# Mixture-of-experts stage: each expert's weights fetched once, tokens stationary in the matrix products

## The chip, the cores and the metric

One core of one Trainium2 chip. The time is device microseconds (us) from launch to end; lower is better. All data are float32.

## The reference, cut to what matters

A two-layer tower on 8 images of 257 tokens of width 256. Each layer ends with a mixture of experts: layer 0 has 15 experts and every token goes to 3, layer 1 has 32 and every token goes to 4. One expert has an up product of 256 to 512 values, a gate, and a down product of 256 to 256:

```
# layer 0
h = einsum('td,efd->etf', xt, fc1_w) + fc1_b[:, None, :]
xh, g = h[..., :F], h[..., F:]
a = gelu(g) * xh * geglu_mult[:, None, :]
yexp = einsum('etf,edf->etd', a, fc2_w) + fc2_b[:, None, :]
y = einsum('etd,te->td', yexp, comb)        # comb: the weights of the chosen experts
# layer 1, with h from w1 and b1
glu = minimum(h_even, 7); lin = clip(h_odd, -7, 7)
a = glu * sigmoid(1.702 * glu) * (lin + 1)
```

## The kernel before

The program runs phase after phase, with a barrier between them. A layer's mixture of experts (`moe_layer`) is an input phase, `routing_phase`, `experts_phase` and an adding phase. Routing sorts the (token, expert) pairs by expert into tiles of 128 slots, no tile holding two experts. There is a fixed number of tiles, M = 64 in layer 0 and 96 in layer 1; `te` holds each tile's expert, `idcols` its token ids, `wcols` its routing weights.

`experts_phase` does the tiles in order, with work spread over the engines' own queues and semaphores as the only links:

- SP: per tile, it reads the tile's expert number into a register (L1250) and starts one DMA of that expert's up weights, down weights and bias columns, 771 KB, into one of four buffers `w` (L1251); tile t waits for the down product of tile t-4.
- POOL: step t issues an indirect DMA that gathers tile t's tokens (L1265), then one that adds the result of tile t-7 into a sum in DRAM (the scatter, L1273). Gather t waits for the transposes of tile t-4 (four buffers `xg`); scatter t waits for the landing of scatter t-2, since the two sums take turns.
- PE: per tile two transposes of the tokens (L1291), 16 matrix passes for the gate half and the linear half of the up product (L1302; weights stationary, 128 token columns moving), and the down product of the tile before (L1311, tokens stationary, 256 columns moving). A float32 product of one call shows as two MATMUL records, a transpose as one. The order is: transposes t+1, up t, down t-1, in a loop of four tiles.
- ACT: copies the transposed tokens from PSUM (L1336), applies the gate's function (L1343, L1346), and copies the result times the routing weight (L1353). L1353 waits for the scatter of four tiles before.
- DVE: adds the bias, which is a column here, clips, and multiplies gate and linear half (L1380 to L1400).

The middle values come out of the up product with features on partitions, so that they feed the down product as they are.

Of the kernel before, what the change touches and what calls it, by code (L numbers as in the profile page):

```python
# [12 lines left out]
D = 256  # L13
P = 128
# [22 lines left out]
F = 256  # L37
# [956 lines left out]
def routing_phase(nc, h, ident, m, lg, comb, te, idcols, wcols):  # L994
# [6 lines left out]
    with Phase(nc, f"rt{m.n}") as ph:  # L1001
# [66 lines left out]
        def _(dve):  # L1068
# [138 lines left out]
def experts_phase(nc, ident, m, te, idcols, wcols):  # L1207
# [5 lines left out]
    R = 4  # L1213
    NI = M // R
    WC = KC * 2 * F + KC * D + 6
    with Phase(nc, f"ex{m.n}") as ph:
        sb, sem = ph.sb, ph.sem
        w = [sb(f"w{r}", [P, WC]) for r in range(R)]
        xg = [sb(f"xg{r}", [ETILE, D]) for r in range(R)]
        y = [sb(f"y{r}", [ETILE, D]) for r in range(R)]  # L1220
        xT = [sb(f"xT{q}", [P, KC, ETILE]) for q in range(2)]
        g = [sb(f"g{q}", [P, KC, ETILE]) for q in range(2)]
        li = [sb(f"li{q}", [P, KC, ETILE]) for q in range(2)]
        mid = [sb(f"mid{q}", [P, KC, ETILE]) for q in range(2)]
        glu = [sb(f"glu{q}", [P, KC, ETILE]) for q in range(2)] if not m.first else None
        px, pg, pl, py = ([ph.ps(f"{n}{q}") for q in range(2)] for n in ("px", "pg", "pl", "py"))
        w_in, x_in, y_out = ([sem(f"{n}{r}") for r in range(R)] for n in ("w_in", "x_in", "y_out"))
        g_ps, l_ps, li_ready = (sem(n) for n in ("g_ps", "l_ps", "li_ready"))
        xt_ps, xt_ready, g_ready, mid_ready, y_ps, y_ready, own_v = (sem(n) for n in (
            "xt_ps", "xt_ready", "g_ready", "mid_ready", "y_ps", "y_ready", "own_v"))  # L1230
        glu_ready = sem("glu_ready")
        block = ph.block()

        def up(r, c, f):
            return w[r][:, c * 2 * F + f * P:c * 2 * F + (f + 1) * P]

        def down(r, f):
            o = KC * 2 * F + f * D
            return w[r][:, o:o + D]

        def col(r, n):
            o = KC * 2 * F + KC * D + n
            return w[r][:, o:o + 1]

        @block.sync
        def _(sp):
            def load(i, r):
                t = R * i + r
# [4 lines left out]
            for r in range(R):  # L1253
                load(0, r)
            with sp.Fori(1, NI) as i:
                for r in range(R):
                    load(i, r)

        @block.gpsimd
        def _(pool):  # L1260
            LAG = 7

            def gather(t):
                free(pool, xt_ps, t - 3)
                nc.gpsimd.indirect_dma_start(xg[t % R][:], None, m.table,  # L1265
                                             bass.IndirectOffsetOnAxis(idcols[:, t:t + 1], 0)).then_inc(x_in[t % R], 16)

            def scatter(t):

                pool.wait_ge(y_ready, t + 1)  # L1270
                if t >= 2:
                    pool.wait_ge(y_out[(t - 2) % R], 16 * ((t - 2) // R + 1))
                nc.gpsimd.indirect_dma_start(m.sums[t % 2], bass.IndirectOffsetOnAxis(idcols[:, t:t + 1], 0), y[t % R][:], None,  # L1273
                                             compute_op=ALU.add).then_inc(y_out[t % R], 16)
# [6 lines left out]
            for r in range(R):  # L1281
                pool.wait_ge(y_out[r], 16 * NI)

        @block.tensor
        def _(pe):
            def transposes(i, r):
                t, q = R * i + r, r % 2
                pe.wait_ge(x_in[r], 16 * i + 16)
                free(pe, xt_ready, t - 1)
                for c in range(KC):  # L1290
                    last = nc.tensor.transpose(px[q][:, 0, c * P:(c + 1) * P], xg[r][:, c * P:(c + 1) * P], ident[:])  # L1291
                last.then_inc(xt_ps, 1)

            def up_products(i, r):
                t, q = R * i + r, r % 2
                pe.wait_ge(w_in[r], 16 * i + 16)
                pe.wait_ge(xt_ready, t + 1)
                free(pe, mid_ready, t - 1)
                for banks, f0, done in ((pg, KC, g_ps), (pl, 0, l_ps)):
                    for f in range(KC):  # L1300
                        for c in range(KC):
                            last = nc.tensor.matmul(banks[q][:, 0, f * P:(f + 1) * P], up(r, c, f0 + f), xT[q][:, c],  # L1302
                                                    start=c == 0, stop=c == KC - 1)
                    last.then_inc(done, 1)

            def down_products(i, r):
                t, q = R * i + r, r % 2
                pe.wait_ge(mid_ready, t + 1)
                free(pe, y_ready, t - 1)
                for f in range(KC):  # L1310
                    last = nc.tensor.matmul(py[q][:, 0, 0:D], mid[q][:, f], down(r, f), start=f == 0, stop=f == KC - 1)  # L1311
                last.then_inc(y_ps, 1)

            def four_tiles(i, first=False, last=False):
                for r in range(R):
                    if not (last and r == R - 1):
                        transposes(*((i, r + 1) if r < R - 1 else (i + 1, 0)))
                    up_products(i, r)
                    if not (first and r == 0):
                        down_products(*((i, r - 1) if r > 0 else (i - 1, R - 1)))  # L1320

            transposes(0, 0)
            four_tiles(0, first=True)
            with pe.Fori(1, NI - 1) as i:
                four_tiles(i)
            four_tiles(NI - 1, last=True)
            down_products(NI - 1, R - 1)

        @block.scalar
        def _(act):  # L1330
            A_ = nc.scalar.activation

            def copy_x(i, r):
                t, q = R * i + r, r % 2
# [3 lines left out]
            def gates(i, r):  # L1338
                t, q = R * i + r, r % 2
                if m.first:  # L1340
                    act.wait_ge(g_ps, t + 1)
                    for f in range(KC):
                        last = A_(g[q][:, f], pg[q][:, 0, f * P:(f + 1) * P], ACT.Gelu, bias=col(r, KC + f))  # L1343
                else:
                    act.wait_ge(glu_ready, t + 1)
                    last = A_(g[q][:], glu[q][:], ACT.Gelu_apprx_sigmoid)  # L1346
                last.then_inc(g_ready, 1)

            def copy_y(i, r):
                t, q = R * i + r, r % 2  # L1350
                act.wait_ge(y_ps, t + 1)
                free(act, y_out[r], 16 * i)
                A_(y[r][:], py[q][:, 0, 0:D], ACT.Copy, scale=wcols[:, t:t + 1]).then_inc(y_ready, 1)  # L1353

            def four_tiles(i, first=False, last=False):
                for r in range(R):
                    if not (last and r == R - 1):
                        copy_x(*((i, r + 1) if r < R - 1 else (i + 1, 0)))
                    gates(i, r)
                    if not (first and r == 0):  # L1360
                        copy_y(*((i, r - 1) if r > 0 else (i - 1, R - 1)))

            copy_x(0, 0)
            four_tiles(0, first=True)
            for i in range(1, NI - 1):
                four_tiles(i)
            four_tiles(NI - 1, last=True)
            copy_y(NI - 1, R - 1)

        @block.vector  # L1370
        def _(dve):
            V = nc.vector
            own = Own(dve, own_v)
            with own.loop(NI, R) as i:
                for r in range(R):
                    t, q = R * i + r, r % 2
                    if m.first:
                        dve.wait_ge(l_ps, t + 1)
                        for f in range(KC):
                            last = V.tensor_scalar(li[q][:, f], pl[q][:, 0, f * P:(f + 1) * P], col(r, f),  # L1380
                                                   col(r, 2 * KC + f), ALU.add, ALU.mult)
                        own(last)
                        dve.wait_ge(g_ready, t + 1)
                        V.tensor_tensor(mid[q][:], li[q][:], g[q][:], ALU.mult).then_inc(mid_ready, 1)
                    else:

                        dve.wait_ge(g_ps, t + 1)
# [944 lines left out]
```

## Time and profile before

| | |
|---|---|
| median of 3 runs (lowest, highest) | 2013.81 us (2013.12, 2019.54) |
| profiled execution: span from first to last instruction | 2016.1 us |
| expert stage of layer 0: first gather to last scatter | 548.0 to about 791 us |
| expert stage of layer 1: first gather to last scatter | 1620.5 to about 1981 us |
| tiles in the two stages | 64 and 96 |

No other time of the profiled execution is given than its span; it lies 2.3 us above the median. Busy time is what an engine spent on instructions; the timeline gives start, duration, engine, line, operation, and in brackets the idle time before with what ended it. A wait for several semaphores is put down to the one that came last by the profile, which can be the wrong one.

### The profile page before, as it was taken

The page shows a single profiled execution, that of the slowest core. Times are in us where ns is not written, and L with a number is a line of the kernel's source. Part 1 is how long each engine was busy: PE and PEld are TensorE (multiplying, and loading weights), DVE is VectorE, ACT ScalarE, POOL GpSimd, SP SyncE. Part 2 cuts the span into 40 slices and gives each one's busy share as a digit, 9 for nine tenths or more (in the row PEclk, how much of TensorE's full clock was granted, in tenths as well). Part 3 has the DMA queues.
Part 4 walks back from the last instruction along what each step waited for, and adds up shares of the span by engine and source line. Part 5 has one row for each costly group of instructions (what it writes and reads, how often), then busy time and mean ns, then how long its engine had stood idle before and what let it go on. Part 6 is the DMA issues. An engine that isn't in the chain of part 4 may idle for free. (4 is left out here: it accounts for less than half of the span.)

```text
span 2016.1 us, 37284 instructions
## 1 busy us (share of the span) xinstructions
PE 1409.8 (70%) x13394; PEld 1164.9 (58%) x13394; DVE 1054.2 (52%) x3354; ACT 628.4 (31%) x1582; POOL 691.5 (34%) x621
## 2 busy tenths in 40 slices
PE   0536986983888884661975446999843478888885
PEld 0536764763687773441865334777743468777773
DVE  8973344329133331641369953777446745555554
ACT  0001332112243332110577533666321333322221
POOL 6530000004266776300710020201110657766762
PEclk9995897995599997775988867999855789999996
DMA  1000001001199996333036584545003079999995
GB/s 46 1 1 22 1 1 43 21 28 82 34 289 301 291 287 159 98 102 98 25 119 274 250 297 144 180 139 174 1 15 134 0 234 308 306 282 278 295 283 145
DMA packets 144407, 291.80 MB, mean 145 GB/s; under 512 B 28088, under 2 KB 113796, under 8 KB 141716
## 3 DMA queue, kind: packets, MB, share of 16 engines
q1 hardware_dynamic: 104852, 243.75, 34.8%
q0 software_dynamic: 39424, 46.31, 11.2%
q8 instruction: 81, 1.33, 0.3%
q14 instruction: 50, 0.41, 0.1%
HBM read 209.85 MB, written 80.05 MB: 144 GB/s over the span
## 5 line engine op out<-in xcount | busy, mean ns | idle before, releaser
L1273 POOL DMA_INDIRECT moe_sum<-ex_y,moe_idcols x160 | 255.1, 1594 | 127.7 <-ACT ex_y L1353 84.5
L1759 PE MATMUL bi_ps<-bi_pos,bi_spread 64*32 64x128 f32 x4128 | 140.4, 291 | 90.8 <-ACT bi_spread L1769 48.3
L1302 PE MATMUL ex_pg<-ex_xT,ex_w 128*128 128x128 f32 x1280 | 179.7, 284 | 26.3 <-DMA ex_w<-in_m_w 20.2
L1265 POOL DMA_INDIRECT ex_xg<-moe_rows,moe_idcols x160 | 159.0, 994 | 103.9 <-issue 72.1
L1759 PEld LDWEIGHTS bi_ps<-bi_pos,bi_spread 64*32 64x32 f32 x4128 | 120.6, 116 | 110.8 <-ACT bi_spread L1769 58.5
L1302 PEld LDWEIGHTS ex_pg<-ex_xT,ex_w 128*128 128x128 f32 x1280 | 157.0, 193 | 45.5 <-issue 27.4
L1353 ACT ACTIVATE ex_y<-ex_py,moe_wcols 128x256 f32<-128x256 f32 x160 | 75.8, 474 | 321.4 <-DMA moe_sum<-ex_y,moe_idcols 278.7
L1302 PE MATMUL ex_pl<-ex_xT,ex_w 128*128 128x128 f32 x1280 | 171.2, 277 | 0.0
L1311 PE MATMUL ex_py<-ex_w,ex_mid 128*128 128x256 f32 x640 | 165.4, 381 | 1.0 <-DVE ex_mid L1400 0.6
L1302 PEld LDWEIGHTS ex_pl<-ex_xT,ex_w 128*128 128x128 f32 x1280 | 158.0, 194 | 0.0
L2188 ACT ACTIVATE a_pr<-a_sc,a_nm 128x257 f32<-128x257 f32 x256 | 115.6, 500 | 102.2 <-DVE a_nm L2144 102.1
L417 PE MATMUL s_ps<-s_x,s_q 64*64 64x32 f32 x1024 | 66.4, 311 | 105.8 <-DVEq L365 104.4
L2144 DVE CUSTOM_DVE_ANT_0 a_sc<-a_pss,a_bt 128x257 f32<-128x257 f32 x256 | 93.7, 422 | 67.6 <-DMA a_bt<-attn_bias 39.1
L417 PEld LDWEIGHTS s_ps<-s_x,s_q 64*64 64x64 f32 x1024 | 65.9, 221 | 106.4 <-DVEq L365 104.5
L1804 DVE TENSOR_TENSOR bi_T<-bi_Ct,bi_Dt 128x18 f32<-128x18 f32 (+21 forms) x784 | 116.0, 239 | 0.5
L1311 PEld LDWEIGHTS ex_py<-ex_w,ex_mid 128*128 128x128 f32 x640 | 109.9, 192 | 10.2 <-DVE ex_mid L1400 1.0
L1291 PE MATMUL ex_px<-ident,ex_xg 128*128 128x128 f32 x320 | 65.8, 288 | 64.8 <-DMA ex_xg<-moe_rows,moe_idcols 63.9
L1380 DVE TENSOR_SCALAR ex_li<-ex_pl,ex_w 128x128 f32<-128x128 f32 x128 | 46.7, 406 | 121.1 <-PE ex_pl L1302 119.7
L1389 DVE TENSOR_SCALAR ex_glu<-ex_pg,ex_w 128x128 f32<-128x128 f32 x192 | 58.5, 347 | 77.5 <-PE ex_pg L1302 77.5
L1291 PEld LDWEIGHTS ex_px<-ident,ex_xg 128*128 128x128 f32 x320 | 39.7, 143 | 100.7 <-DMA ex_xg<-moe_rows,moe_idcols 55.7
L1058 POOL MEMSET rt_ones<- 86x86 f32 (+1 forms) x2 | 0.4, 188 | 281.2 <-POOLq L102 281.2
L2034 PE MATMUL a_pss<-a_km,a_qb 32*128 32x257 f32 x512 | 52.3, 446 | 57.0 <-POOL a_km L1974 32.3
(354 smaller groups left out, 2828.8 us busy)
## 6 DMA issues: line engine op xcount, KB each, us to landing
ex_w<-in_m_w SPq DMA_DIRECT2D x160, 771.0 KB, 6.2
a_bt<-attn_bias SPq DMA_DIRECT2D x64, 516.0 KB, 6.0
attn_bias<-bi_T SPq DMA_DIRECT2D x14, 2322.0 KB, 7.9
moe_sum<-rt_zero SPq DMA_DIRECT2D x4, 2304.0 KB, 9.5
pj_yg<-moe_sum POOLq DMA_DIRECT2D x16, 258.0 KB, 10.2
out_yg<-moe_sum SPq DMA_DIRECT2D x16, 256.0 KB, 3.9
ex_xg<-moe_rows,moe_idcols POOLq DMA_INDIRECT x160, 5.5
moe_sum<-ex_y,moe_idcols POOLq DMA_INDIRECT x160, 6.2
```

Source lines behind the costliest of these rows:

```text
L417: last = nc.tensor.matmul(ps[(g + half) % 4][0:NB, 0, NA * B * hl:NA * B * (hl + 1)], q[rows, part, :, h0 + hl], x[rows, part, :, :, h0 + hl],
L1265: nc.gpsimd.indirect_dma_start(xg[t % R][:], None, m.table, bass.IndirectOffsetOnAxis(idcols[:, t:t + 1], 0)).then_inc(x_in[t % R], 16)
L1273: nc.gpsimd.indirect_dma_start(m.sums[t % 2], bass.IndirectOffsetOnAxis(idcols[:, t:t + 1], 0), y[t % R][:], None, compute_op=ALU.add).the ...
L1291: last = nc.tensor.transpose(px[q][:, 0, c * P:(c + 1) * P], xg[r][:, c * P:(c + 1) * P], ident[:])
L1302: last = nc.tensor.matmul(banks[q][:, 0, f * P:(f + 1) * P], up(r, c, f0 + f), xT[q][:, c], start=c == 0, stop=c == KC - 1)
L1311: last = nc.tensor.matmul(py[q][:, 0, 0:D], mid[q][:, f], down(r, f), start=f == 0, stop=f == KC - 1)
L1353: A_(y[r][:], py[q][:, 0, 0:D], ACT.Copy, scale=wcols[:, t:t + 1]).then_inc(y_ready, 1)
L1389: last = V.tensor_scalar(glu[q][:, f], pg[q][:, 0, f * P:(f + 1) * P], col(r, KC + f), LIMIT, ALU.add, ALU.min)
L1759: last = nc.tensor.matmul(ps[s % 4][g * MB:(g + 1) * MB, i // 3, (i % 3) * NBK:(i % 3 + 1) * NBK], spread[s % 2][rw, c, i], pos[rw, table, ...
L1804: return V.tensor_tensor(bass.AP(Tc, to, [[CMAX * SP, P], *tv]), bass.AP(Cc, ci, [[CMAX * NBK, P], *cv]), bass.AP(Dt, di, [[SP * NBK, P], ...
L2144: V.tensor_tensor_reduce(out=sc[n % 2][:, r], in0=pss[r][:, 0, 0:S], in1=bt[t % 2][:, head(g, r), 0:S], scale=-SCALE, scalar=3e38, op0=ALU ...
L2188: A_(pr[t % 2][:, head(g, r)], sc[n % 2][:, r], ACT.Exp, bias=nm[n % 2][:, r:r + 1], scale=-1.0).then_inc(p_ready, 1)
```

## The change

The weights now stay on chip: SP fetches each expert's weights (`w`, 769 KB in layer 0, 768 KB in layer 1) and its bias row spread over 128 partitions (`bias`, 256 KB) once, in expert order, into a ring of R = 15 or 16 places. It starts expert e, then waits for expert e-1 and counts it in `w_ready`. From the 17th expert of layer 1 on it first waits until the last tile of expert e-16 is done (`ends`, which routing now writes). PE and DVE read four experts' numbers at a time into registers and address the ring by them; the loops are written out. The up product has the tokens stationary and 512 weight columns moving, so that its result has tokens on partitions; the bias is added as a row, and the middle values are transposed on PE (`mid_transposes`) and copied back (`copy_mid`: on DVE in layer 0 with the multiplier, on ACT in layer 1). The down product now is two tiles behind the up product. POOL's code keeps its order and its waits. The lines below are the diff, cut; the sizes in `layout` change with it.

```diff
@@ routing_phase
             own(V.tensor_copy(te[:], tef[:]))
+            own(V.tensor_copy(ends[:], end[0:1]))
@@ experts_phase
-    R = 4
+    X = 4
+    R = min(E, 16)
+        w, bias = sb("w", [P, R, WC]), sb("bias", [P, R, 2 * F])
+        def load_experts(eng, t):
+            _, values = nc.values_load_multi_w_load_instructions(te[0:1, t:t + 4], engines=[eng.engine], min_val=0, max_val=E - 1)
+            return values
+        def slot(v):
+            return v if E <= R else v & (R - 1)
+        def part(tile, v, o, n):
+            return tile[:, bass.ds(slot(v), 1), o:o + n].rearrange("p o n -> p (o n)")
@@ sync
-                free(sp, y_ps, t - 3)
-                e = sp.value_load(te[0:1, bass.ds(t, 1)], min_val=0, max_val=E - 1)
-                sp.dma_start(w[r][:], m.A["w"][bass.ds(e, 1)].rearrange("o p n -> (o p) n")).then_inc(w_in[r], 16)
+            def landed(e):
+                sp.wait_ge(w_in[e % R], 32 * (e // R + 1))
+                sp.sem_inc(w_ready, 1)
+            for e in range(E):
+                if e >= R:
+                    gone = sp.value_load(ends[0:1, e - R:e - R + 1], min_val=0, max_val=M)
+                    sp.wait_ge(done, gone + 1)
+                sp.dma_start(w[:, e % R], m.A["w"][e]).then_inc(w_in[e % R], 16)
+                sp.dma_start(bias[:, e % R], m.A["b1"][e:e + 1].to_broadcast([P, 2 * F])).then_inc(w_in[e % R], 16)
+                if e:
+                    landed(e - 1)
+            landed(E - 1)
@@ tensor
-                pe.wait_ge(w_in[r], 16 * i + 16)
                 pe.wait_ge(xt_ready, t + 1)
-                for banks, f0, done in ((pg, KC, g_ps), (pl, 0, l_ps)):
-                    for f in range(KC):
-                        for c in range(KC):
-                            last = nc.tensor.matmul(banks[q][:, 0, f * P:(f + 1) * P], up(r, c, f0 + f), xT[q][:, c],
+                free(pe, hb_ready, t - 1)
+                pe.wait_ge(w_ready, experts[t] + 1)
+                for c in range(KC):
+                    last = nc.tensor.matmul(pu[q][:, 0], xT[q][:, c], part(w, experts[t], c * 2 * F, 2 * F),
+            def mid_transposes(t):
+                pe.wait_ge(mid_ready, t + 1)
+                for f in range(KC):
+                    last = nc.tensor.transpose(pm[q][:, 0, f * P:(f + 1) * P], mid[q][:, f * P:(f + 1) * P], ident[:])
+            for t in range(M + 2):
+                if t < M and t % 4 == 0:
+                    for n, v in enumerate(load_experts(pe, t)):
+                        experts[t + n] = v
+                if t + 1 < M:
+                    transposes(t + 1)
+                if t < M:
+                    up_products(t)
+                if 1 <= t <= M:
+                    mid_transposes(t - 1)
+                if t >= 2:
+                    down_products(t - 2)
@@ scalar, per step t: copy_x(t + 1), gates(t), in layer 1 copy_mid(t - 1), copy_y(t - 2)
+                    A_(g[q][:], hb[q][:, F:2 * F], ACT.Gelu).then_inc(g_ready, 1)
+                A_(midT[q][:], pm[q][:, 0, 0:F].rearrange("p (c t) -> p c t", c=KC), ACT.Copy).then_inc(mt_ready, 1)
@@ vector, per step t: load_experts every fourth t, biased(t), product(t), in layer 0 copy_mid(t - 1)
+                V.tensor_tensor(hb[q][:], pu[q][:, 0], part(bias, experts[t], 0, 2 * F), ALU.add).then_inc(hb_ready, 1)
+                if not m.first:
+                    V.tensor_scalar(hb[q][:, F:2 * F], hb[q][:, F:2 * F], LIMIT, None, ALU.min).then_inc(glu_ready, 1)
+                    V.tensor_scalar(hb[q][:, 0:F], hb[q][:, 0:F], -LIMIT, LIMIT, ALU.max, ALU.min).then_inc(li_ready, 1)
+                    last = V.tensor_tensor(mid[q][:], hb[q][:, 0:F], g[q][:], ALU.mult)                      # layer 0
+                    last = V.scalar_tensor_tensor(mid[q][:], hb[q][:, 0:F], 1.0, g[q][:], ALU.add, ALU.mult)  # layer 1
+                for f in range(KC):
+                    last = V.tensor_scalar(midT[q][:, f], pm[q][:, 0, f * P:(f + 1) * P],
+                                           part(w, experts[t], KC * 2 * F + KC * D + f, 1), None, ALU.mult)
```

## Rows read from the trace of the kernel before

**Rows 1.** The page: busy share of each engine, and DMA busy share in 40 slices.

```profile
PE 1409.8 (70%) x13394; PEld 1164.9 (58%) x13394; DVE 1054.2 (52%) x3354; ACT 628.4 (31%) x1582; POOL 691.5 (34%) x621
...
DMA  1000001001199996333036584545003079999995
```

**Rows 2.** Windows, eighth gather to last: length, PE, PEld, DVE, ACT, POOL busy, clock, DMA share.

```profile
563.54:770.42 206.88, 179.66 (x1289) 159.63 (x1288) 67.05 (x174) 75.59 (x232) 144.68 (x113) 0.99 0.98 294
1635.84:1958.09 322.25, 282.32 (x1995) 244.18 (x1994) 177.62 (x543) 97.99 (x270) 228.70 (x176) 1.00 0.98 292
```

**Rows 3.** DMA queues: packets, MB, share of sixteen engines over the span.

```profile
q1 hardware_dynamic: 104852, 243.75, 34.8%
q0 software_dynamic: 39424, 46.31, 11.2%
```

**Rows 4.** DMA issues: count, KB each, median us from issue to landing.

```profile
ex_w<-in_m_w SPq DMA_DIRECT2D x160, 771.0 KB, 6.2
...
ex_xg<-moe_rows,moe_idcols POOLq DMA_INDIRECT x160, 5.5
moe_sum<-ex_y,moe_idcols POOLq DMA_INDIRECT x160, 6.2
```

**Rows 5.** Timeline of POOL in the stage of layer 0.

```profile
563.54 0.94 POOL L1265 DMA_INDIRECT ex_xg<-moe_rows,moe_idcols  x1 [1.93 <-PE ex_px L1291]
...
566.72 0.99 POOL L1265 DMA_INDIRECT ex_xg<-moe_rows,moe_idcols  x1 [0.30 <-issue]
568.02 1.57 POOL L1273 DMA_INDIRECT moe_sum<-ex_y,moe_idcols  x1 [0.30 <-issue]
569.89 0.99 POOL L1265 DMA_INDIRECT ex_xg<-moe_rows,moe_idcols  x1 [0.30 <-issue]
...
587.81 1.58 POOL L1273 DMA_INDIRECT moe_sum<-ex_y,moe_idcols  x1 [2.59 <-DMA moe_sum<-ex_y,moe_idcols]
```

**Rows 6.** Timeline of PE: one tile, from its transposes to the next ones.

```profile
562.89 0.38 PE L1291 MATMUL ex_px<-ident,ex_xg 128*128 128x128 f32 x2
563.11 1.06 PE L1302 MATMUL ex_pg<-ex_xT,ex_w 128*128 128x128 f32 x8
...
564.89 1.03 PE L1311 MATMUL ex_py<-ex_w,ex_mid 128*128 128x256 f32 x4
565.76 0.38 PE L1291 MATMUL ex_px<-ident,ex_xg 128*128 128x128 f32 x2
```

**Rows 7.** Instructions of L1250, the read of a tile's expert: ns min/median/max.

```profile
L1250 SPq FUSED_REGOPS  x312: 37/152/178, 547.7 to 1959.5; - x156
L1250 SPq TENSOR_LOAD <-moe_te x160: 262/269/702, 547.2 to 1959.2; - x160
```

**Rows 8.** PE's sequencer at the loop's branch, and PE's transposes behind that branch.

```profile
L1324 PEldq COMPARE_BRANCH  x1: 231/231/231, 580.0 to 580.0; - x1
...
582.24 0.38 PE L1291 MATMUL ex_px<-ident,ex_xg 128*128 128x128 f32 x2
```

**Rows 9.** Vector and scalar instructions of the nearest shapes: ns min/median/max, or mean.

```profile
L990 DVE TENSOR_TENSOR h<-rt_pb,h x12: 686/687/687, 526.7 to 545.5; 86x512 f32<-86x512 f32 x12
L1380 DVE TENSOR_SCALAR ex_li<-ex_pl,ex_w x128: 401/408/413, 560.2 to 781.1; 128x128 f32<-128x128 f32 x128
L1397 DVE TENSOR_SCALAR ex_li<-ex_li x96: 293/294/636, 1633.2 to 1971.3; 128x256 f32<-128x256 f32 x96
L1400 DVE TENSOR_TENSOR ex_mid<-ex_li,ex_g x96: 424/426/497, 1633.5 to 1971.6; 128x256 f32<-128x256 f32 x96
L1346 ACT ACTIVATE ex_g<-ex_glu 128x256 f32<-128x256 f32 x96 | 40.0, 416 | 38.2 <-DVE ex_glu L1389 38.2
```

**Rows 10.** Scatters: those of layers 0 and 1, and landing at layer 0's end.

```profile
L1273 POOL DMA_INDIRECT moe_sum<-ex_y,moe_idcols x64: 1549/1586/1794, 564.8 to 789.4; - x64
...
L1273 POOL DMA_INDIRECT moe_sum<-ex_y,moe_idcols x96: 1560/1586/1776, 1637.1 to 1979.1; - x96
...
DMA to landing us min/median/max: 3.7/3.8/3.8
```

More of the change, by code:

```diff
@@ L1221, in experts_phase @@
         xT = [sb(f"xT{q}", [P, KC, ETILE]) for q in range(2)]
[L1222 to L1227, printed above, removed]
@@ L1280, in _, with transposes @@
                     scatter(t - LAG)
-            for r in range(R):
-                pool.wait_ge(y_out[r], 16 * NI)
+            for r in range(X):
+                pool.wait_ge(y_out[r], 16 * (M // X))
         @block.tensor
         def _(pe):
-            def transposes(i, r):
-                t, q = R * i + r, r % 2
-                pe.wait_ge(x_in[r], 16 * i + 16)
+            experts = {}
+            def transposes(t):
+                q = t % 2
+                pe.wait_ge(x_in[t % X], 16 * (t // X + 1))
@@ L1309, in down_products @@
+            def down_products(t):
+                q = t % 2
+                pe.wait_ge(mt_ready, t + 1)
                 free(pe, y_ready, t - 1)
                 for f in range(KC):
[L1311 to L1327, printed above, removed]
+                    last = nc.tensor.matmul(py[q][:, 0, 0:D], midT[q][:, f], part(w, experts[t], KC * 2 * F + f * D, D),
+                                            start=f == 0, stop=f == KC - 1)
+                last.then_inc(done, 1)
+            pe.sem_inc(done, 1)
@@ L1331, in _, with copy_x, gates @@
             A_ = nc.scalar.activation
-            def copy_x(i, r):
-                t, q = R * i + r, r % 2
+            def copy_x(t):
+                q = t % 2
                 act.wait_ge(xt_ps, t + 1)
                 A_(xT[q][:], px[q][:, 0, 0:D].rearrange("p (c t) -> p c t", c=KC), ACT.Copy).then_inc(xt_ready, 1)
-            def gates(i, r):
-                t, q = R * i + r, r % 2
+            def gates(t):
+                q = t % 2
                 if m.first:
-                    act.wait_ge(g_ps, t + 1)
-                    for f in range(KC):
-                        last = A_(g[q][:, f], pg[q][:, 0, f * P:(f + 1) * P], ACT.Gelu, bias=col(r, KC + f))
+                    act.wait_ge(hb_ready, t + 1)
+                    A_(g[q][:], hb[q][:, F:2 * F], ACT.Gelu).then_inc(g_ready, 1)
@@ L1344, in gates @@
                 else:
                     act.wait_ge(glu_ready, t + 1)
[L1346 to L1368, printed above, removed]
+                    A_(g[q][:], hb[q][:, F:2 * F], ACT.Gelu_apprx_sigmoid).then_inc(g_ready, 1)
+            def copy_mid(t):
+                q = t % 2
+                act.wait_ge(mt_ps, t + 1)
+                free(act, done, t if t >= 2 else 0)
+                A_(midT[q][:], pm[q][:, 0, 0:F].rearrange("p (c t) -> p c t", c=KC), ACT.Copy).then_inc(mt_ready, 1)
@@ new lines, in copy_y @@
+            def copy_y(t):
+                act.wait_ge(done, t + 2)
+                free(act, y_out[t % X], 16 * (t // X))
+                A_(y[t % X][:], py[t % 2][:, 0, 0:D], ACT.Copy, scale=wcols[:, t:t + 1]).then_inc(y_ready, 1)
+            copy_x(0)
+            for t in range(M + 2):
+                if t + 1 < M:
+                    copy_x(t + 1)
+                if t < M:
+                    gates(t)
+                if not m.first and 1 <= t <= M:
+                    copy_mid(t - 1)
+                if t >= 2:
+                    copy_y(t - 2)
@@ new lines, in product @@
+            def product(t):
+                q = t % 2
+                dve.wait_ge(g_ready, t + 1)
+                free(dve, mt_ps, t - 1)
+                if m.first:
+                    dve.wait_ge(hb_ready, t + 1)
+                    last = V.tensor_tensor(mid[q][:], hb[q][:, 0:F], g[q][:], ALU.mult)
+                else:
+                    dve.wait_ge(li_ready, t + 1)
+                    last = V.scalar_tensor_tensor(mid[q][:], hb[q][:, 0:F], 1.0, g[q][:], ALU.add, ALU.mult)
+                last.then_inc(mid_ready, 1)
@@ new lines, in copy_mid @@
+            def copy_mid(t):
+                q = t % 2
+                dve.wait_ge(mt_ps, t + 1)
+                free(dve, done, t if t >= 2 else 0)
+                for f in range(KC):
+                    last = V.tensor_scalar(midT[q][:, f], pm[q][:, 0, f * P:(f + 1) * P],
+                                           part(w, experts[t], KC * 2 * F + KC * D + f, 1), None, ALU.mult)
+                last.then_inc(mt_ready, 1)
+            for t in range(M + 1):
+                if t < M and t % 4 == 0:
+                    for n, v in enumerate(load_experts(dve, t)):
+                        experts[t + n] = v
+                if t < M:
+                    biased(t)
+                    product(t)
+                if m.first and t >= 1:
+                    copy_mid(t - 1)
```

110 lines of the change are left out of this document (38 added, 72 removed).

## The prediction, made before the change was run

> **What bounds the kernel now.** I read the page first: no engine is busy for more than 70% of the span, but the DMA row stands at 9 in two stretches [rows 1]. Their times are those of the two expert stages. The windows view, cut at two starts of a gather, then gives the pace of each stage: layer 0 needs 206.88 us for 56 tiles, 3.69 us each, and layer 1 needs 322.25 us for 88 tiles, 3.66 us each; in both the DMA engines are busy 0.98 of the time and TensorE's clock is granted at 0.99 to 1.00, its upper level of 2.4 GHz [rows 2].
>
> Does that DMA share come from the weights? The queues' rows give a price per byte: q1 spent 34.8% of 2016.1 us on 243.75 MB, 2.88 us per MB, and q0, which carries gathers and scatters, 11.2% on 46.31 MB, 4.88 us per MB [rows 3]. A tile's 771 KB of weights [rows 4] are 0.79 MB, 2.27 us; its gather and scatter of 128 KB each are 0.26 MB, 1.28 us. Together 3.55 us, against 0.98 x 3.69 = 3.62 and 0.98 x 3.66 = 3.59. So the stage runs at the pace of the DMA engines, and the weights are nearly two thirds of it.
>
> What comes next? POOL: in a window it is busy 144.68 / 56 = 2.58 us per tile in layer 0 and 228.70 / 88 = 2.60 in layer 1 [rows 2], and there are 0.30 us before each of its two instructions even where nothing holds it, so that an unhindered step takes 3.18 to 3.20 us; the timeline shows one of 569.89 - 566.72 = 3.17, and further down what a late landing adds, 2.59 us before one scatter [rows 5]. Then PE: an unhindered tile takes 2.87 us, made of 0.22 for the transposes, 1.78 for the up product and 0.87 for the down product [rows 6]. So even with the DMA engines free, no more than about 0.5 us per tile is to be had while POOL's code stays.
>
> **The change, part by part.**
>
> *Weights.* Out: 160 fetches. In: 47 of 769 + 256 KB, 1.05 MB or 3.02 us of DMA time each. The stage of layer 0 then wants 64 x 1.28 + 15 x 3.02 = 127 us of DMA time, that of layer 1 96 x 1.28 + 32 x 3.02 = 220 us, well under the 64 x 3.18 = 204 and 96 x 3.20 = 307 us that POOL takes. But the fetches come early: SP keeps two experts under way until the ring is full. At a pace of 3.45 us they get 3.45 - 1.28 = 2.17 us of DMA time per tile, so one expert per 1.39 tiles: the first 15 or 16 last 21 to 22 tiles. Some five are in before the eighth gather, 15.5 us after the stage's start; about 15 and 17 tiles of my windows remain under full DMA load. There I take 3.45 us, halfway between POOL's 3.18 and the 3.69 of now, as the DMA engines stay full but PE no longer waits for weights. PE needs a new expert only every 64 / 15 = 4.3 or 96 / 32 = 3 tiles, so no tile should wait for one. SP's wait for `done` holds back only experts that are 16 ahead; behind it in SP's queue stands the count of the expert before, which PE wants some 15 experts later.
>
> *Landings.* A scatter waits for the one two steps before. A landing takes a median of 6.2 us now [rows 4], close to two steps of POOL, and 3.8 us at the stage's end, when the weights are in [rows 10]. Once the ring is full this wait goes. What is late next is POOL itself.
>
> *PE's work.* The up product streams as many columns as before (1024 per tile), so I leave it at 1.78; fewer weight loads might gain some of that, and I take nothing. The two transposes of the middle values cost 0.22, like those of the tokens. Sum 0.22 + 1.78 + 0.22 + 0.87 = 3.09 us, just under POOL's step.
>
> *Register reads on PE and DVE.* The trace has such reads on SP alone: 0.269 us for the load and 0.152 for the register work, 0.42 per value [rows 7]. PE does four of them before every fourth tile, 1.68 us. Hidden, they cost nothing; exposed, 0.42 per tile, and PE's tile is 3.51. What hides them is the sequencer's lead over the array: it was at the loop's branch at 580.0 (0.23 us long), while the transposes behind that branch began at 582.24, some 2 us later [rows 8]. In the new order its lead ends at the wait for the copied middle values of tile t-2, which I work out below to come some 2.5 us after the end of an up product, leaving it about 0.5 + 0.22 + 0.87 = 1.6 us. So nearly all is hidden, at most 0.1 us per tile is not, and PE stands at 3.1 to 3.2. The register arithmetic for the ring's addresses stands before products of 0.22 us and longer, behind which I count it as hidden, too.
>
> *DVE and ACT.* In layer 0 DVE has the bias addition over 512 columns, 0.69, the product, 0.43, and two copies of 128 columns, 0.41 each [rows 9]: 1.94 us, more than now (67.05 / 56 = 1.20) but under 3.2. As a chain behind the up product: 0.69, gate 0.42, product 0.43, copies 0.82, some 2.5 us with the semaphores. PE asks for it 0.22 + 0.87 + 0.22 + 1.78 + 0.22 = 3.3 us after that product; each 0.1 us over this would cost 6.4 us in layer 0. In layer 1 DVE has 0.69 + 2 x 0.29 + 0.43 = 1.70, less than its 177.62 / 88 = 2.02 now, and ACT gets one copy more on 97.99 / 88 = 1.11. The down product's extra tile of delay is covered by POOL's lag: its scatter comes seven tiles behind the gather.
>
> *POOL's instructions against DVE's.* Layer 1 already has one TENSOR_SCALAR from SBUF to SBUF per tile (L1397) and layer 0 has none, yet scatters take a median of 1586 ns in both [rows 10]; L1397 itself has a median of 294 and a maximum of 636 ns [rows 9], so that DVE is the one that waits, seldom. I count nothing for the second one. The Trainium skill (SBUF — State Buffer, SBUF: two separate sides) says that a DVE instruction in a mode using the shared port locks GpSimd out, and that DMAs issued by GpSimd then stand for want of descriptors. By that rule, POOL's equal medians disagree so far; it is a rival below.
>
> *The rest.* The `ends` copy in routing (one small DVE instruction per layer, at most the 0.29 of L1397 [rows 9]), one more tile to fill the pipeline; the last eight scatters follow one another's landings and hide the longer tail. Together 2.5 us.
>
> **The sum.** Where the ring is full POOL at 3.18 to 3.20 and PE at 3.1 to 3.2 run nearly level, and either will wait for the other now and then: 3.25 in layer 0, and 3.30 in layer 1, where 16 more experts arrive in bursts. Layer 0: 206.9 - (15 x 3.45 + 41 x 3.25) = 21.9 us saved. Layer 1: 322.3 - (17 x 3.45 + 71 x 3.30) = 29.3. Less 2.5: 48.7 us off the profiled span of 2016.1, and as that stands 2.3 us over the median, **1965 us**.
>
> Bounds. POOL without any stall saves 56 x (3.69 - 3.18) + 88 x (3.66 - 3.20) = 69 us: 1944. Its instructions were shorter (0.94 and 1.55) where DVE did little [rows 5, 10], which would give 3.09 and 1930. With the reads exposed, 3.51 where the ring is full and 3.6 before: 9.0 + 11.8 - 2.5 = 18 us saved, 1995.
>
> **Rivals.**
> - *PE's sequencer sets the pace.* The reads are exposed: 1995. For it: four in a row are as long as the lead that I give the sequencer. Against it: that lead was 2 us with a branch in it [rows 8].
> - *Slower: the reads on PE cost far more than on SP.* PE's tile passes the present 3.67 from 0.58 us of exposed time per tile on. The longest load on SP was 0.702, the longest register work 0.178 [rows 7]: if each read costs 0.88 and all of it shows (say because the load waits until the array is empty), PE's tile is 3.97, which adds 56 x 0.28 + 88 x 0.31 + 2.5 = 45 us: 2059. Against it: SP's median is a third of that. The Trainium skill (DMA: Bandwidth & Descriptors, Latency and other measured facts) gives a floor of about 600 ns for such a load; by that rule, as an estimate, the tile would be 3.84 and the time 2040; the trace's 0.27 disagrees for SP, and no row shows PE.
> - *No effect.* The landings stay at 6.2 us because gathers and scatters delay one another, and POOL stalls as now: within a few us of 2014. For it: POOL does wait for scatters now [rows 5]. Against it: 3.8 us when the weights were in [rows 10].
> - *The port.* POOL stands still for both of layer 1's TENSOR_SCALARs: 3.20 + 0.58 = 3.78 us, layer 1 loses 10, layer 0 gains 22: 2005.
>
> **How the numbers follow.** Forecast 0.72, PE's sequencer 0.12, port 0.03, no effect 0.05, slower 0.08. A run tells 0.3%, about 6 us, from no change. Faster: the first three, 0.87. Of no effect I put 0.03 within 0.3% and 0.02 above: slower 0.10. The range goes from 1938, between the two lower bounds, to 1997, which takes in the sequencer's case; what it leaves out, above and below, is under 0.2.
>
> **What would show it.** Right: 47 fetches of weights; DMA share near full for some 70 us of each stage and then near 0.4; landings of scatters near 4 us; POOL's steps of 3.2 us with 0.30 before each instruction. Wrong: PE tiles of over 3.4 us with the array idle before the transposes of every fourth tile (reads); POOL instructions of over 1.8 us in layer 1 (port); DVE's copies ending after PE's mid transposes of the next tile; PE idle for `w_ready`.

## The result: 33 us faster, two thirds of the forecast

The changed kernel takes **1982.0 us**, median of 4 runs (1975.3 to 1986.4), against 2015.3 for the kernel before (2013.1 to 2019.5, 4 runs): a ratio of 0.9844, 95% interval 0.9807 to 0.9881. The forecast was 1965 in a range of 1938 to 1997. The profiled execution took 1986.4 us, its span 1984.6 against 2016.1.

Of the span's 31.5 us, 17.0 come from the window of layer 0 (eighth gather to last, 206.88 to 189.92 us), 12.9 from that of layer 1 (322.25 to 309.38), and the remaining 1.6 from the ends: shorter tails from the last gather to the last scatter (-1.8 and -3.5) and slower starts up to the eighth gather (+1.9 and +1.2), with small shifts between. But each window has two halves that are nothing alike. Cut where POOL stops stalling, the windows view gives (columns as in [rows 2]):

```profile
568.26:611.53 43.27, 38.88 (x147) 22.49 (x146) 20.83 (x52) 13.98 (x38) 25.75 (x20) 1.00 0.97 311
611.53:758.18 146.65, 143.07 (x552) 84.78 (x551) 75.43 (x184) 49.80 (x138) 118.60 (x93) 1.00 0.51 83
1620.19:1781.64 161.45, 147.61 (x529) 83.74 (x528) 72.70 (x179) 59.19 (x176) 109.62 (x84) 0.96 0.87 247
1781.64:1929.57 147.93, 144.61 (x553) 85.09 (x552) 77.19 (x186) 62.23 (x188) 119.88 (x92) 1.00 0.51 83
```

While weights come in (I call these the loaded tiles), layer 0's ten tiles take 4.33 us each and layer 1's 42 tiles 3.84 each, **longer than the 3.69 and 3.66 of before** [rows 2]. Without fetches the 46 free tiles of each layer take 3.19 and 3.22, and the DMA share is 0.51, as PE is busy for 0.98 of the time. So there is a large gain in 92 of the 144 tiles, and part of it is given back in the rest.

The page shows the same: DMA slices at 8, 6 and 5 in layer 0, where [rows 1] had 9, and a higher share of PE.

```profile
PE 1428.8 (72%) x11794; PEld 1031.9 (52%) x11794; DVE 1056.1 (53%) x3228; ACT 638.0 (32%) x1614; POOL 694.1 (35%) x621
...
DMA  1000001002086554333036685555003069775545
```

The DMA view (queues, then issues with median us to landing) against [rows 3, 4]: q1 has lost 77 MB, the weights are 47 fetches, and over the whole kernel a scatter's landing has fallen from 6.2 to 3.8 us.

```profile
q1 hardware_dynamic: 95348, 166.73, 24.2%
q0 software_dynamic: 39424, 46.31, 13.2%
...
ex_w<-in_m_w SPq DMA_DIRECT2D x32, 768.0 KB, 5.5
ex_bias<-in_m_b SPq DMA_DIRECT2D x47, 256.0 KB, 7.0
ex_w<-in_m_w SPq DMA_DIRECT2D x15, 769.0 KB, 5.8
...
moe_sum<-ex_y,moe_idcols POOLq DMA_INDIRECT x160, 3.8
```

That median hides the slow part. The same view of 1620 to 1780 us alone, and of 568 to 612 us, gives

```profile
moe_sum<-ex_y,moe_idcols POOLq DMA_INDIRECT x42, 6.1
...
moe_sum<-ex_y,moe_idcols POOLq DMA_INDIRECT x10, 7.1
```

POOL's timeline shows what it does, stalled while layer 0's ring fills and free at its end:

```profile
592.02 0.99 POOL L1267 DMA_INDIRECT ex_xg<-moe_rows,moe_idcols  x1 [0.30 <-issue]
596.77 1.61 POOL L1275 DMA_INDIRECT moe_sum<-ex_y,moe_idcols  x1 [3.76 <-DMA moe_sum<-ex_y,moe_idcols]
...
605.06 0.99 POOL L1267 DMA_INDIRECT ex_xg<-moe_rows,moe_idcols  x1 [0.30 <-issue]
609.64 1.59 POOL L1275 DMA_INDIRECT moe_sum<-ex_y,moe_idcols  x1 [3.59 <-ACT ex_y L1367]
...
746.71 1.59 POOL L1275 DMA_INDIRECT moe_sum<-ex_y,moe_idcols  x1 [0.30 <-issue]
748.61 1.00 POOL L1267 DMA_INDIRECT ex_xg<-moe_rows,moe_idcols  x1 [0.30 <-issue]
749.91 1.59 POOL L1275 DMA_INDIRECT moe_sum<-ex_y,moe_idcols  x1 [0.31 <-issue]
```

There are two kinds of stall. One is the wait for the scatter two steps before, as in [rows 5]. In the other, ACT has not yet written the tile that is to be scattered. Beside them PE waits for tokens. The waits view of 1620 to 1780 us, POOL and then PE, gives their sums (us in total, times, longest):

```profile
POOL moe_sum L1275 <- DMA moe_sum<-ex_y,moe_idcols: 15.8, 11, 3.7
POOL moe_sum L1275 <- ACT ex_y L1367: 12.7, 7, 3.3
...
PE ex_px L1295 <- DMA ex_xg<-moe_rows,moe_idcols: 12.6, 10, 3.8
```

On PE, a free tile and those with register reads before them (timeline; the tile without reads is 664.40 - 661.38 = 3.02 us, four together 667.83 - 655.12 = 12.71, 3.18 each):

```profile
655.12 0.41 PE L1295 MATMUL ex_px<-ident,ex_xg 128*128 128x128 f32 x2 [0.25 <-issue]
...
661.38 0.38 PE L1295 MATMUL ex_px<-ident,ex_xg 128*128 128x128 f32 x2
661.59 1.89 PE L1304 MATMUL ex_pu<-ex_w,ex_xT 128*128 x4
663.32 0.38 PE L1313 MATMUL ex_pm<-ident,ex_mid 128*128 128x128 f32 x2
663.53 1.03 PE L1321 MATMUL ex_py<-ex_w,ex_midT 128*128 x4
664.40 0.38 PE L1295 MATMUL ex_px<-ident,ex_xg 128*128 128x128 f32 x2
...
667.83 0.41 PE L1295 MATMUL ex_px<-ident,ex_xg 128*128 128x128 f32 x2 [0.23 <-issue]
...
1669.40 0.69 PE L1295 MATMUL ex_px<-ident,ex_xg 128*128 128x128 f32 x2 [3.01 <-DMA ex_xg<-moe_rows,moe_idcols]
1669.89 3.73 PE L1304 MATMUL ex_pu<-ex_w,ex_xT 128*128 x4
```

The last two lines are a late gather: PE stands for 3.01 us, and the up product behind it takes 3.73 us in place of 1.89.

### The profile page after: what moved, and what is told of

It reads as the page before. It is cut to its first block and busy times, and to the rows that moved or that the text cites. A ratio compares the mean times of both kernels' runs of the same rounds, so it can differ in the third digit from the quotient of the medians.

```text
span 1984.6 us, 34630 instructions
## 1 busy us (share of the span) xinstructions
PE 1428.8 (72%) x11794; PEld 1031.9 (52%) x11794; DVE 1056.1 (53%) x3228; ACT 638.0 (32%) x1614; POOL 694.1 (35%) x621
## 3 DMA queue, kind: packets, MB, share of 16 engines
q8 instruction: 99, 1.62, 0.3%
## 5 line engine op out<-in xcount | busy, mean ns | idle before, releaser
L1304 PE MATMUL ex_pu<-ex_w,ex_xT 128*128 x640 | 314.2, 614 | 0.7
L1388 DVE TENSOR_TENSOR ex_hb<-ex_pu,ex_bias 128x512 f32<-128x512 f32 x160 | 110.7, 692 | 238.3 <-PE ex_pu L1304 238.2
L1321 PE MATMUL ex_py<-ex_w,ex_midT 128*128 x640 | 166.2, 383 | 0.2 <-DVE ex_midT L1411 0.2
L1304 PEld LDWEIGHTS ex_pu<-ex_w,ex_xT 128*128 128x128 f32 x640 | 111.7, 194 | 89.9 <-issue 87.2
L1321 PEld LDWEIGHTS ex_py<-ex_w,ex_midT 128*128 128x128 f32 x640 | 110.3, 192 | 9.3 <-issue 0.7
L1356 ACT ACTIVATE ex_g<-ex_hb 128x256 f32<-128x256 f32 x96 | 40.0, 416 | 192.6 <-DVE ex_hb L1391 192.6
L1201 PE MATMUL rt_pid<-rt_hot_t,rt_hot_p 86*128 86x128 f32 (+1 forms) x280 | 61.5, 404 | 46.0 <-ACT rt_hot_t L1177 46.0
L1052 POOL TENSOR_SCALAR rt_hot_t<-rt_count,rt_tile_f,rt_tok 86x64 f32<-86x64 f32 (+1 forms) x68 | 64.7, 970 | 78.3 <-DVEq L1143 78.3
L1313 PEld LDWEIGHTS ex_pm<-ident,ex_mid 128*128 128x128 f32 x320 | 45.1, 142 | 87.7 <-issue 68.9
L1201 PEld LDWEIGHTS rt_pid<-rt_hot_t,rt_hot_p 86*128 86x128 f32 (+1 forms) x280 | 58.1, 280 | 49.1 <-issue 24.6
```

Of the source, the lines that this page charges most:

```text
L1201: last = nc.tensor.matmul(pid[:, 0, 0:2 * M], hot_p[:, t, k], hot_t[:, t, k].rearrange("p z m -> p (z m)"), start=t == 0 and k == 0, stop= ...
L1304: last = nc.tensor.matmul(pu[q][:, 0], xT[q][:, c], part(w, experts[t], c * 2 * F, 2 * F), start=c == 0, stop=c == KC - 1)
L1321: last = nc.tensor.matmul(py[q][:, 0, 0:D], midT[q][:, f], part(w, experts[t], KC * 2 * F + f * D, D), start=f == 0, stop=f == KC - 1)
L1388: V.tensor_tensor(hb[q][:], pu[q][:, 0], part(bias, experts[t], 0, 2 * F), ALU.add).then_inc(hb_ready, 1)
```

## Experiments

Two theories stood against each other for the 17 us that were missing. **Traffic:** the fetches make gathers and scatters land late, and the tiles during the filling pay. **Reads:** PE, with its register reads, runs so nearly level with POOL that each disturbance of one becomes a stall of the other. Unless stated, each kernel is the changed one with the edit shown; ratios are to the kernel before on the same chip.

| run | edit | median us | ratio [95%] | us per tile, layer 0 / 1 |
|---|---|---|---|---|
| changed kernel | - | 1982.0 | 0.984 [0.981, 0.988] | 3.391 / 3.516 |
| e1 | one fetch in all | 1943.8 | 0.966 [0.964, 0.968] | 3.241 / 3.244 |
| e6 | reads moved | 1978.2 | 0.982 [0.978, 0.987] | 3.383 / 3.531 |
| e9 | reads moved, fetches paced | 1972.2 | 0.979 [0.974, 0.983] | 3.390 / 3.479 |
| e4 | reads doubled | 2027.7 | 1.006 [1.004, 1.008] | 3.659 / 3.806 |
| e2 | fetches paced | 1972.3 | 0.980 [0.977, 0.983] | 3.416 / 3.449 |
| e3 | rows of 2 KB | 1975.6 | 0.981 [0.979, 0.983] | 3.368 / 3.486 |
| e5 | one expert under way | 1964.7 | 0.976 [0.972, 0.980] | 3.378 / 3.399 |
| e11 | e5 with rows of 2 KB | 1959.2 | 0.976 [0.971, 0.981] | 3.295 / 3.378 |
| e12 | e5, biases after weights | 1987.4 | 0.990 [0.985, 0.995] | 3.297 / 3.711 |
| e7 | fetch per tile, 4 buffers | 2228.9 | 1.108 [1.101, 1.115] | 4.811 / 4.698 |
| e10 | fetch per tile, 8 buffers | 2047.8 | 1.021 [1.015, 1.026] | 3.723 / 3.766 |

**e1, one fetch.** Only expert 0 is fetched.

```
-            return v if E <= R else v & (R - 1)
+            return v & 0
...
+            sp.dma_start(w[:, 0], m.A["w"][0]).then_inc(w_in[0], 16)
+            sp.dma_start(bias[:, 0], ...).then_inc(w_in[0], 16)
...
-                sp.dma_start(w[:, e % R], m.A["w"][e]).then_inc(w_in[e % R], 16)
-                sp.dma_start(bias[:, e % R], ...).then_inc(w_in[e % R], 16)
+                sp.sem_inc(w_ready, 1)
```

> Left out: 46 of the 47 fetches; every tile computes with expert 0's weights and bias, all else stays (register reads, waits, transposes). Theory A (the tiles that were slow while the ring filled waited for late landings of gathers and scatters, which the weights' traffic delays): from the eighth gather to the last every POOL step takes 3.2 us, 179 us in layer 0 and 282 in layer 1 instead of 189.9 and 309.4, scatters land in a median of 3.8 us from the start, total about 1942. Rival B (the longer chain of register reads, second transposes and copies fills slowly, whatever the DMA engines do): both stretches and the total stay, 1975 to 1985.

1943.8 us. In the windows view both layers run at 3.24 us per tile with PE busy for 0.99 of the time, and from 1620 to 1780 us (DMA view) scatters land in 3.8 us:

```profile
556.16:737.64 181.48, 179.20 (x703) 108.12 (x702) 96.34 (x237) 65.38 (x176) 145.16 (x112) 1.00 0.50 81
1593.97:1879.42 285.45, 281.67 (x1092) 166.67 (x1091) 151.92 (x367) 120.85 (x363) 229.17 (x177) 1.00 0.50 81
...
moe_sum<-ex_y,moe_idcols POOLq DMA_INDIRECT x50, 3.8
```

So the fetches cost the changed kernel 38 us, 32.4 of them in the two windows (499.3 - 466.9), and 3.24 is what the new code takes with no fetch in its way. Traffic holds.

**e6 and e9, reads moved.** PE reads the next four experts behind the up product of the fourth tile, earlier than now; e9 does so in e2.

```
-                if t < M and t % 4 == 0:
-                    for n, v in enumerate(load_experts(pe, t)):
-                        experts[t + n] = v
...
+                if t + 1 < M and (t + 1) % 4 == 0:
+                    read(t + 1)
                 if 1 <= t <= M:
                     mid_transposes(t - 1)
```

> PE reads the next four experts' numbers right behind the up product of the tile before instead of in front of the next transposes; as many reads as before. PE's 0.4 us before every fourth tile go, its tile is 3.02 us, 0.17 below POOL's step. Theory C (PE is so near to POOL's pace that it can't make up for a late gather, so each one is passed on): steps of 3.19 us where the ring is full as before, but fewer stalls while it fills, layer 0 near 184 and layer 1 near 298 us from the eighth gather to the last, total near 1965. If only the scatters' own two-step wait costs time there: no change, 1975 to 1985.

> Both edits, fetches spread and one at a time, PE's reads moved. Theory C: PE makes up for the short bursts, steps near 3.2 us all along, layer 0 near 181 and layer 1 near 286 us, total near 1950. If the reads don't matter: as the paced run, 1972.

Nothing moves: 3.383 and 3.531 us per tile, and e9 equals e2. The edit did what it was meant to: between 640 and 750 us PE's timeline has no idle time left that the reads end, where the changed kernel has 0.23 to 0.25 us before every fourth tile. So the reads were not what cost the 17 us.

**e4, reads doubled.** PE reads the same four numbers twice.

```
                 if t < M and t % 4 == 0:
+                    load_experts(pe, t)
                     for n, v in enumerate(load_experts(pe, t)):
```

> PE reads the four experts' numbers twice. Now PE stands 0.4 us before every fourth tile. If a read beyond the sequencer's lead shows in full: 1.0 us more per four tiles, PE's tile 3.37 us, which sets the pace where the ring is full, 3.37 instead of 3.19: 46 tiles in each layer, 16 us more, about 1998. If the lead hides it: no change, 1975 to 1985.

It costs 46 us, where 16 were expected. The timeline of PE, with a window around its first two lines (clock in the column before the DMA share), shows two losses:

```profile
684.79 0.41 PE L1295 MATMUL ex_px<-ident,ex_xg 128*128 128x128 f32 x2 [1.83 <-issue]
685.18 3.67 PE L1304 MATMUL ex_pu<-ex_w,ex_xT 128*128 x4
...
728.80 0.41 PE L1295 MATMUL ex_px<-ident,ex_xg 128*128 128x128 f32 x2 [1.62 <-issue]
729.13 1.98 PE L1304 MATMUL ex_pu<-ex_w,ex_xT 128*128 x4
...
684.70:688.70 4.00, 3.91 (x7) 1.59 (x8) 0.00 (x0) 0.38 (x1) 2.16 (x2) 0.57 0.50 96
```

The second 1.0 us of reads shows at 684.79 as 1.6 us more of idle array (1.83 against 0.23), and over the next 4 us the granted clock is 0.57, so that the up product runs mostly at the lower level, 1.2 GHz, and takes 1.8 us more. This second loss is the rarer one. Of the 35 sets whose reads end PE's idle time (each stage's first set left out), 27 have an up product of 1.98 us, as at 728.80, behind idle times of 1.28 to 1.97 us; 8 have one of 2.65 to 3.67 us, behind 1.62 to 2.11 us. Over the 40 sets the mean price is 45.7 / 40 = 1.1 us, about the added reads. One set is mostly hidden, a second one is not.

**e2, fetches paced.** An expert is asked for once the one before it has landed and the last tile of the one four before is done, so that the fetches spread over the stage.

```
+                if e:
+                    landed(e - 1)
-                if e >= R:
-                    gone = sp.value_load(ends[0:1, e - R:e - R + 1], ...)
+                if e >= 4:
+                    gone = sp.value_load(ends[0:1, e - 4:e - 4 + 1], ...)
...
-                if e:
-                    landed(e - 1)
```

> Expert e is fetched only when expert e-4's last tile is done, and one expert at a time, so that 15 or 32 fetches are spread over the stage. Theory A, with late landings in short bursts: 0.65 us lost per expert, as in the spread part of layer 1 now, instead of some 1.05: layer 0 near 185, layer 1 near 299, total near 1967. If a fetch costs the same wherever it stands: 1982. Rival B: 1975 to 1985. Against all: if PE comes to wait for an expert, over 1990.

1972.3 us, 10 better, between its two forecasts. The scatters' landings from 1620 to 1780 us fall to 4.7, but now nearly all tiles have a fetch beside them.

**e3, short rows.** The weights of an expert come in three transfers with rows of 2 KB in place of one with 6 KB.

```
-                sp.wait_ge(w_in[e % R], 32 * (e // R + 1))
+                sp.wait_ge(w_in[e % R], 64 * (e // R + 1))
...
-                sp.dma_start(w[:, e % R], m.A["w"][e]).then_inc(w_in[e % R], 16)
+                for a, b in ((0, 2 * F), (2 * F, 4 * F), (4 * F, WC)):
+                    sp.dma_start(w[:, e % R, a:b], m.A["w"][e][:, a:b]).then_inc(w_in[e % R], 16)
```

> The weights of an expert come in three DMAs with rows of 2 KB instead of one with rows of 6 KB; same bytes, same order. Theory A in the form that a gather's or scatter's packet waits behind one long packet of weights on its DMA engine: shorter packets shorten the landings while the ring fills (median 7.1 now in layer 0), steps there of 3.5 instead of 4.3 and 3.8 us, total near 1965. Theory A in the form that only bytes per time count: 1975 to 1985. If more and shorter packets cost the DMA engines more: 1985 to 2000.

1975.6 us: 6 us less, with intervals that overlap, and scatters in layer 1's filling still take 6.3 us. The row's length is not the main thing.

**e5, one expert under way.** Only e2's first edit: two lines move up, so that SP waits for expert e - 1 before it asks for e, not after.

```
             for e in range(E):
+                if e:
+                    landed(e - 1)
...
-                if e:
-                    landed(e - 1)
```

> Expert e is fetched when expert e-1 has landed, one at a time, but as early as the ring allows. It differs from the paced run only in that the fetches stand at the front. If the one-at-a-time part made the paced run faster (shorter landings, a quicker start): near 1972 as well. If the spreading did: 1978 to 1985.

1964.7 us, 17 better than the changed kernel and better than either forecast, with the same bytes in all and no pacing. The waits of the same stretch as above, 1620 to 1780 us, POOL and then PE:

```profile
POOL moe_sum L1275 <- DMA moe_sum<-ex_y,moe_idcols: 13.0, 11, 1.8
...
POOL moe_sum L1275 <- ACT ex_y L1367: 0.3, 1, 0.3
...
PE ex_px L1295 <- DMA ex_xg<-moe_rows,moe_idcols: 7.5, 8, 1.5
```

The scatters still land in 6.2 us, and that wait is nearly as long. What has gone is the other one: 12.7 us of waiting for a finished tile has become 0.3, and PE's longest wait for tokens is 1.5 us and no longer 3.8. The DMA share is no lower than the changed kernel's 0.87:

```profile
1606.00:1780.00 174.00, 164.27 (x619) 94.42 (x617) 87.69 (x209) 69.15 (x208) 128.63 (x99) 1.00 0.90 237
```

So what e5 gives back does not come of a lower DMA share: two experts' transfers under way at once cost more than one. Of e1's 38 us it is nearly half. The clock, too, stays at 1.00, where the changed kernel had 0.96. Not separated is the rate: from 1620 to 1780 us e5 fetches somewhat less than the changed kernel (DMA view, the changed kernel first):

```profile
q1 hardware_dynamic: 7971, 28.79, 51.7%
...
q1 hardware_dynamic: 6912, 25.17, 49.5%
```

Nor is the gain the same everywhere. In the profiles 10.2 us of it lie in layer 1's window, 6.5 in the two starts (14.1 and 13.3 us up to the eighth gather, not 17.4 and 16.5), and only 0.8 in layer 0's window, where 20 tiles at 3.66 us have taken the place of 10 at 4.33 and 10 free ones.

**e11 and e12.** e11 is e5 with e3's rows; e12 is e5 with the biases asked for only when the weights have landed (`sp.wait_ge(w_in[e % R], 32 * (e // R) + 16)` between the two transfers).

> One expert under way at a time, and its weights in three transfers with rows of 2 KB. If the long rows and the second expert under way each hold back gathers and scatters in their own way, the two gains add up: 1964.7 less some 6 us, 1955 to 1961 us, with scatters of layer 1's filling landing in under 6 us. Rival: both only lower the same crowding, and with one expert under way the row's length no longer matters: 1962 to 1968 us.

> One expert under way at a time, and its biases asked for only when its weights have landed, so that a single transfer is under way. If every transfer under way at once costs its share, the filling tiles get quicker still: 1952 to 1960 us, layer 0's ten loaded tiles under 3.6 us. Rival 1: the biases' 256 KB were never the trouble: 1962 to 1968 us. Rival 2: each expert now takes 5 us and then some 4 for the biases, near the 10 us in which layer 1 uses one up, so experts come late there and PE waits: 1970 us or more, layer 1 at 3.5 us per tile or more.

e11's ratio is that of e5, so by the times its rows add nothing; by its windows they gained 6.5 us (184.5 and 297.2 against 189.1 and 299.1), and which of the two holds stays open. e12 went as its second rival has it: layer 0 as quick as e11's, but in layer 1 experts land every 9.5 us (17 of them in 162 us), no faster than three tiles need them, and PE waits for `w_ready`, by the waits of 1600 to 1940 us:

```profile
PE ex_pu L1305 <- SPq L1249: 27.6, 12, 5.4
```

**e7 and e10, the fetch per tile kept.** The new products with weights fetched for every tile as before, PE reading no register, and all 47 biases loaded at the start; into 4 buffers, then 8.

```
+            def load(t):
+                free(sp, done, t - 6 if t >= 8 else 0)
+                e = sp.value_load(te[0:1, t:t + 1], min_val=0, max_val=E - 1)
+                sp.dma_start(w[:, t % (2 * X)], ...).then_inc(w_in[t % (2 * X)], 16)
```

> The new products without the new fetch: weights come for every tile again into four buffers, the bias rows of all experts once. Theory A: DMA-bound as in the kernel before, 3.6 to 3.8 us per tile, total 2010 to 2035. If the new order of the products is what saved time: 1980.

> The fetch per tile again, with the new products, but into eight buffers in place of four, so that a tile's weights are asked for six tiles ahead and no longer two; PE and DVE's products, landings and copies are otherwise those of the run with four buffers. If the four buffers' late requests made that run's 4.8 us per tile, the pace comes back to what the DMA engines allow: 3.55 us of DMA time per tile at a share of 0.98 is 3.62 to 3.70 us per tile, in all 2015 to 2035 us, so that the new products alone gain nothing and the fewer fetches are the whole of the gain. Rival: the new products themselves are a good part of the gain: 3.4 to 3.5 us per tile, 1985 to 1995 us. Second rival: weights fetched through a register stay late whatever the buffers: 4.5 us or more per tile, 2190 us or more.

e7 missed its expectation, since a buffer comes free only after a down product that is now two tiles late, and its fetch has two tiles left to land: PE waits for weights between 600 and 800 us, 52.2 us in 33 waits. e10 mends that. It is 2% slower than the kernel before, 13 us over what was expected, and most of it lies at the stages' starts, where 15 and 32 biases come beside the first gathers and DVE waits for all of them: eight gathers take 25.4 and 35.8 us in place of 15.5 and 15.3. The windows themselves are 208.5 and 331.4 us against 206.9 and 322.3, with the DMA engines busy for 0.91 and 0.96:

```profile
600.00:800.00 200.00, 171.03 (x640) 97.81 (x638) 87.61 (x214) 61.02 (x159) 139.72 (x106) 0.98 0.91 262
1700.00:1900.00 200.00, 173.62 (x643) 97.77 (x641) 91.21 (x215) 72.49 (x213) 137.66 (x107) 0.98 0.96 280
```

So the new order of the products gains nothing while every tile is fetched, and without the fewer fetches there is no gain. Whether the fewer fetches need the new order is not shown: the old products with once-fetched weights weren't tried.

## Why the prediction was right, and which term was mis-sized

- *The bound.* Right: with the fetches gone (e1) the stage is bound by POOL's and PE's step, 3.24 us.
- *Free tiles.* Forecast 3.25 and 3.30, measured 3.19 and 3.22; POOL's step is 3.19 with 0.30 before each instruction, its scatters land in 3.8 us, as said. The DMA share behind the filling is 0.51, not near 0.4: a tile's gather and scatter take 0.509 x 147 / 46 = 1.63 us of DMA time there (the DMA view of 611 to 758 us gives q0 50.9%), not the 1.28 of the mean price.
- *Loaded tiles: the term that was mis-sized.* The prediction gave 15 tiles at 3.45 us in layer 0 and 17 in layer 1, with the tiles keeping their pace and the fetches taking the DMA time that was left, one expert per 1.39 tiles. It went the other way: the fetches took what they wanted, one expert per tile in layer 0's first 43 us, and the tiles took the rest, 10 at 4.33 us. In layer 1 the "16 more experts in bursts" kept the load up until about 1775 us: the last is asked for at 1768.45 us, as it waits for the last tile of the expert 16 before, near the middle of the stage. That makes 42 tiles at 3.84, not 17, and 161 us at a DMA share of 0.87, not some 70. In place of 185.0 and 293.0 us the windows took 189.9 and 309.4: 4.9 + 16.4 = 21.3 us missing. The halfway value between POOL's step and the old pace was no bound for it: the loaded tiles were slower than the old pace. The ends gave back 4.1 (forecast +2.5, measured -1.6), so the profiled execution is 17.2 us behind the forecast.
- *Why they were so slow.* The step "no tile should wait" was argued for weights alone. No tile waited for those; PE waited for tokens, 12.6 us in layer 1's filling, and POOL for older scatters and for PE's late tiles, 28.5 us. With one expert under way (e5) the long ones of PE's waits and nearly all of POOL's for late tiles are gone. Why two delay a gather so much more than one, at about the same DMA share, the runs don't show.
- *The range.* That 1982 lies within it is in part luck. Its upper end was set for exposed reads, which would have cost some 30 us, and moving the reads (e6) gave back nothing that its times show; the 17 us went to the loaded tiles, for which the range had no case.
- *PE.* Forecast 3.09 us per tile, measured 3.02. The reads take 336 + 4 x (148 + 18) = 1000 ns per four tiles, not 1680, since one load fetches four numbers (instructions of L1236, ns min/median/max):

```profile
L1236 PEldq FUSED_REGOPS  x160: 146/148/171, 559.5 to 1928.2; - x160
L1236 PEldq SEQ_ASSERT  x160: 18/18/32, 559.8 to 1928.5; - x160
...
L1236 PEldq TENSOR_LOAD <-moe_te x40: 328/336/628, 558.9 to 1926.9; - x40
```

  About 0.25 us per four tiles shows as idle array, and the next products are slower by some more: 3.18 per tile against 3.02. "At most 0.1 us per tile" was a little low, and POOL's step covers it.
- *DVE and ACT, and the port.* The bias addition is 692 ns (forecast 0.69), the two limits 294 and 285 (0.29 each), hidden as said; layer 1 with its two TENSOR_SCALARs from SBUF to SBUF ran no slower in e1 than layer 0, which has none (3.244 and 3.241):

```profile
L1388 DVE TENSOR_TENSOR ex_hb<-ex_pu,ex_bias x160: 690/692/694, 565.0 to 1940.1; 128x512 f32<-128x512 f32 x160
L1391 DVE TENSOR_SCALAR ex_hb<-ex_hb x96: 293/294/608, 1618.0 to 1940.8; 128x256 f32<-128x256 f32 x96
L1392 DVE TENSOR_SCALAR ex_hb<-ex_hb x96: 273/285/586, 1618.2 to 1941.1; 128x256 f32<-128x256 f32 x96
```

- *Rivals.* The port and PE's sequencer are out for this kernel (e1, e6); whether its TENSOR_SCALARs ran in a mode that uses the port, no run shows. "No effect" was right about a third of the tiles: landings did stay at 6 to 7 us there. The slower rival's mechanism exists, e4 shows it, but it needs twice the reads. The Trainium skill (DMA: Bandwidth & Descriptors, Latency and other measured facts) gives a floor of some 600 ns for such a load; the trace disagrees on PE as on SP, with medians of 336 and 269 ns [rows 7].

## What to carry to other kernels

Where fewer bytes turn a DMA-bound stage into one bound by an engine, the bytes that are left arrive in a burst, and small indirect transfers on which each tile depends land late in it: here those tiles took 3.84 to 4.33 us against 3.7 before. Price them above the old pace, not below it, and count how long the burst lasts. Asking for the next expert only when the last has landed cost two moved lines and added half as much again to the gain (33 us became about 50), while pacing the fetches gave no more, and asking for the biases only behind the weights (e12) starved PE. Of PE's register reads the first microsecond per four tiles was mostly hidden here, and a second one was paid in full.

## What was not expected of the hardware

- A wait of 2 to 4 us can cost PE about as much again. Behind idle times of 1.83 us (e4) and 3.01 and 3.81 us (the changed kernel) the up product took 3.67 to 3.73 us in place of 1.89, and the granted clock was 0.57 in the 4 us around it in e4. It need not: behind 1.89 and 1.92 us in the changed kernel, and behind 1.97 in e4, it took 1.98. What decides between the two is open.
- The same fetches, at about the same DMA share (0.87 and 0.90), slow layer 1's tiles to 3.84 us with two experts under way (42 tiles), and to 3.52 with one (the 50 from 1607.28 to 1783.45 us in e5).
- One load of four numbers on PE takes 336 ns, hardly more than SP's 269 ns for one [rows 7].
